# Moving layer-norm statistics on VectorE and writing out the last two blocks of a fused AdaLN + MoE kernel

## The diff under test

On VectorE `ln1_stats(i + 2)` moves behind two output tiles and the copy of the transposed rows. On ScalarE `xn_norm(i + 1)` moves ahead of two gate tiles. On TensorE `out_proj` waits for `s_lo` only ahead of the passes that read it, `fc` waits for each quarter of `rT`, and `spread_rstd` waits for the inverse root itself. The loop of stages ends with stage 7; stages 8 and 9 are written out in another order. In stage 7 VectorE computes the inverse root for x1 of block 6 (`chain_x1_before_last`), block 6's rows go to a second buffer (`h2x_last`, now in `front_f`) and are turned ahead of block 7's output projection, x1 of block 7 is added on VectorE, and the transfer of block 7's x1 to the output is issued behind its scatters. The list lengths are read ahead of the waits for the complete lists.

```diff
-        h2x_last = r_sb[:, :, 0:RW]
+        h2x_last = front_f[:, 2 * SUB * D:2 * SUB * D + SUB * RW].rearrange("p (j c) -> p j c", j=SUB)
...
# SyncE, ahead of the experts
+            def lists_complete():
+                sp.wait_ge(S["row_stored"], 16 * NB)
+                sp.wait_ge(S["filled"], 16 * NE)
+                sp.wait_ge(S["scattered"], 16 * 2 * SUB * NB)
...
-            experts(sp, expert)
+            experts(sp, expert, lists_complete)
...
# GpSimd, behind its loop
             run(pool, body)
+            add_x1(NB - 2)
+            h2_rows(NB - 2, h2x_last)
+            payload(NB - 2, h2x_last)
+            scatter(NB - 2, h2x_last)
+            payload(NB - 1, h2x)
+            scatter(NB - 1, h2x)
+            add_x1(NB - 1)
...
# ScalarE, in body
+                if pre:
+                    xn_norm(i + 1)
+                if front:
                     gate(i, 0)
                     gate(i, 1)
-                if pre:
-                    xn_norm(i + 1)
...
             run(act, body)
+            xn2_norm(NB - 2, 0)
+            xn2_norm(NB - 2, 1)
+            keep_rstd(NB - 1)
+            silu_u(NB - 1, 0)
+            silu_u(NB - 1, 1)
+            s_hi(NB - 1)
+            h2T_hi(NB - 2)
+            router_tanh(NB - 2)
+            xn2_norm(NB - 1, 0)
+            xn2_norm(NB - 1, 1)
+            h2T_hi(NB - 1)
+            router_tanh(NB - 1)
...
# VectorE, in body
-                if pre2:
-                    ln1_stats(i + 2)
                 if mid:
                     o_tile(i - 1, 0)
                     o_tile(i - 1, 1)
                     ln2_stats(i - 1, 0)
                 if route:
                     h2T_lo(i - 2)
+                if pre2:
+                    ln1_stats(i + 2)
...
-                if mid and not front:
-                    chain(i)
+                if isinstance(i, int) and i == NB - 1:
+                    chain_x1_before_last()
...
             run(dve, body)
+            b = NB - 1
+            u_scale(b, 0)
+            u_scale(b, 1)
+            s_lo(b, 0)
+            s_lo(b, 1)
+            h2T_lo(b - 1)
+            for j in range(2):
+                o_tile(b, j)
+                x1_last(b, j)
+                ln2_stats(b, j)
+            top2(b - 1)
+            for j in range(2, SUB):
+                o_tile(b, j)
+                x1_last(b, j)
+            for j in range(2, SUB):
+                ln2_stats(b, j)
+            ln2_aggr(b)
+            chain_x1_last()
+            slots(b - 1)
+            h2_last(b)
+            h2T_lo(b)
+            top2(b)
+            slots(b)
...
# TensorE, out_proj
-                if j == 0:
-                    pe.wait_ge(S["s_lo"], (b + 1) * KD)
...
                 for k in range(KI):
                     three(pe, ps, (rT[:, 0, k, t], rT[:, 1, k, t]),
                           (out_w[:, 0, k * D:(k + 1) * D], out_w[:, 1, k * D:(k + 1) * D]), False, False)
+                if j == 0:
+                    pe.wait_ge(S["s_lo"], (b + 1) * KD)
...
             run(pe, body)
+            spread_rstd(NB - 1)
+            turn_h2(NB - 2)
+            out_proj(NB - 1, 0, False)
+            out_proj(NB - 1, 1, False)
+            logits(NB - 2)
+            out_proj(NB - 1, 2, False)
+            out_proj(NB - 1, 3, False)
+            ranks(NB - 2)
+            turn_h2(NB - 1)
+            logits(NB - 1)
+            ranks(NB - 1)
```

More of the change, by code:

```diff
@@ L38 @@
 NEWTON = 3
+LN_STEPS = 4 + 3 * NEWTON
 MASKED = -3.0e38
@@ L272, in adaln_kernel @@
         H_BANK, G_BANK, OUT_BANK = (0, 1, 2, 0), (1, 2, 1, 2), (7, 0, 1, 0)
+        OUT_BANK_LAST = (0, 1, 2, 0)
         ST = 2 * SUB * NE + NE
@@ L285, in adaln_kernel @@
         STAGES = [(i, 0 <= i < NB, 0 <= i - 1 < NB, 0 <= i - 2 < NB, i + 1 < NB, i + 2 < NB)
-                  for i in range(NB + 2)]
+                  for i in range(NB)]
         def run(eng, body):
@@ L308, in wait_alone, with experts @@
             eng.nop().then_inc(S["wait_passed"], 1)
-        def experts(eng, expert):
+        def experts(eng, expert, lists_complete=None):
             for e in range(NE):
@@ L316, in experts @@
                 n = eng.value_load(tab_nt[0:1, e:e + 1], min_val=1, max_val=MAXT - 2)
+                if e == 0 and lists_complete:
+                    lists_complete()
                 expert(e, first, n)
@@ L368, in body @@
                     sp.wait_ge(S["row_done"], b * SUB + SUB)
[L369 to L373, removed]
+                    sp.dma_start(rows_of(moe_acc, b), h2x[:, :, 0:D]).then_inc(S["row_stored"], 16)
+                    sp.dma_start(rt_row[:, :, :].rearrange("p r d -> p (r d)"),
+                                 mod_bc(b + 1, 1, 3)).then_inc(S["rt_loaded"], 16)
                 if isinstance(i, int) and i == 2:
@@ L378, in _ @@
             run(sp, body)
+            sp.wait_ge(S["x1_done"], (NB - 1) * SUB)
+            sp.dma_start(xr[:, :, :], rows_of(x_rows, NB - 1)).then_inc(S["xr_loaded"], 16)
+            sp.dma_start(ga_row[:, :], mod_bc(NB - 1, 0, 1)).then_inc(S["ga_loaded"], 16)
+            sp.wait_ge(S["row_done"], (NB - 1) * SUB)
+            sp.dma_start(rt_row[:, :, :].rearrange("p r d -> p (r d)"), mod_bc(NB - 1, 1, 3))\
+                .then_inc(S["rt_loaded"], 16)
+            sp.dma_start(rows_of(moe_acc, NB - 2), h2x_last[:, :, 0:D]).then_inc(S["row_stored"], 16)
+            sp.wait_ge(S["row_done"], NB * SUB)
+            sp.dma_start(rows_of(moe_acc, NB - 1), h2x[:, :, 0:D]).then_inc(S["row_stored"], 16)
             sp.wait_ge(S["fill_rows_ready"], 1)
@@ L404, in expert @@
                     load_meta(row)
+            def lists_complete():
+                sp.wait_ge(S["row_stored"], 16 * NB)
+                sp.wait_ge(S["filled"], 16 * NE)
+                sp.wait_ge(S["scattered"], 16 * 2 * SUB * NB)
             sp.wait_ge(S["tables_ready"], 1)
-            sp.wait_ge(S["scattered"], 16 * 2 * SUB * NB)
-            sp.wait_ge(S["row_stored"], 16 * NB)
-            sp.wait_ge(S["filled"], 16 * NE)
-            experts(sp, expert)
+            experts(sp, expert, lists_complete)
             total = sp.value_load(tab_g0[0:1, NE:NE + 1], min_val=1, max_val=MAXT - 2)
@@ L483, in scatter, with add_x1, h2_rows @@
                             in_=rows[:, j, :], in_offset=None).then_inc(S["scattered"], 16)
+            def add_x1(b):
+                wait_alone(pool, S["x1_done"], (b + 1) * SUB)
+                wait_alone(pool, S["beta_stored"], (b + 1) * 16)
+                pool.dma_start(rows_of(out_rows, b), x1[:, :, :], accum_op=ALU.add).then_inc(S["x1_stored"], 16)
+            def h2_rows(b, rows):
+                pool.wait_ge(S["rt_loaded"], (b + 1) * 16)
+                for j in range(SUB):
+                    pool.wait_ge(S["xn2_done"], b * SUB + j + 1)
+                    pool.tensor_tensor(rows[:, j, 0:D], xn2[:, j, :], rt_row[:, 0, :], ALU.mult)\
+                        .then_inc(S["h2_step"], 1)
+                    pool.wait_ge(S["h2_step"], b * SUB + j + 1)
+                    pool.tensor_tensor(rows[:, j, 0:D], rows[:, j, 0:D], rt_row[:, 1, :], ALU.add)\
+                        .then_inc(S["row_done"], 1)
             def body(i, front, mid, route, pre, pre2):
@@ L487, in body @@
                     b = i - 2
[L489 to L493, removed]
+                    add_x1(b)
                     if not (isinstance(b, int) and b == 0):
                         pool.wait_ge(S["row_stored"], b * 16)
[L497 to L506, removed]
+                        pool.wait_ge(S["scattered"], b * (32 * SUB))
+                    h2_rows(b, h2x)
                 if mid:
@@ L510, in body @@
                 if route:
-                    rows = h2x if mid else h2x_last
-                    payload(i - 2, rows)
-                    scatter(i - 2, rows)
+                    payload(i - 2, h2x)
+                    scatter(i - 2, h2x)
             pool.wait_ge(S["b2_loaded"], 16)
@@ L637, in xn2_norm @@
                 if half == 0:
-                    act.wait_ge(S["ln_ready"], b + 4)
+                    act.wait_ge(S["ln_ready"], b + 5 if isinstance(b, int) and b == NB - 1 else b + 4)
                     if not (isinstance(b, int) and b == 0):
@@ L644, in xn2_norm, with h2T_hi, router_tanh @@
                         .then_inc(S["xn2_done"], 1)
+            def h2T_hi(b):
+                for k in range(KD):
+                    act.wait_ge(S["h2T_ps"], b * KD + k + 1)
+                    act.activation(h2T[:, 0, k, :], bank[6 + k][:, :], ACT.Copy).then_inc(S["h2T_hi"], 1)
+            def router_tanh(b):
+                act.wait_ge(S["mask_done"], b + 1)
+                if not (isinstance(b, int) and b == 0):
+                    act.wait_ge(S["payload"], b * 5)
+                act.activation(tanh_w[:, :], dlt[:, :], ACT.Tanh, scale=0.5).then_inc(S["weights_done"], 1)
             def mixer_weights_hi():
@@ L687, in body @@
                     h_hi(i, 3)
+                if pre:
```

(128 more changed lines are left out.)

## The computation

```python
h = _layernorm(x) * (1 + ca) + sa
x = x + ga * attn(h)        # in_proj -> grouped conv * silu(gate) -> layernorm -> fc, silu -> cproj -> + residual -> out_w
h = _layernorm(x) * (1 + cb) + sb
# MoE with top-2 routing; relu(h W1 + b1) W2 + b2, weighted, summed, then a layernorm of (h + sum)
x = x + gb * ffn(h)
```

## The kernel as it stood

| | before |
|---|---|
| median of 3 runs | 897.2 us (896.1 to 899.52) |
| the profiled execution, its own time | 898.54 us |
| its span | 896.3 us |
| mean granted TensorE clock | 0.902 of full speed |
| PE / DVE / ACT / POOL busy, share of the span | 82% / 59% / 39% / 44% |
| 307.0 to 345.3 us (stage 6): PE busy, granted clock | 37.01 us, 0.96 |
| 382.3 to 447.7 us (stages 8 and 9, lists): PE busy, granted clock | 18.20 us, 0.60 |
| 447.7 to 896.3 us (experts and end): PE busy, granted clock | 396.59 us, 0.95 |

### One profiled run, no edit

One profiled execution on the slowest core, in us unless ns is written; L12 is line 12 of the kernel. 1 busy time (PEld: TensorE's weight loads), 2 busy tenths in 40 slices (PEclk: granted clock), 3 DMA queues, 4 the chain that ended last, 5 costly groups with the idle time before them and its releaser, 6 DMA issues.

```text
span 896.3 us, 18370 instructions
## 1 busy us (share of the span) xinstructions
PE 730.8 (82%) x6372; PEld 554.6 (62%) x6372; DVE 527.6 (59%) x1258; ACT 351.7 (39%) x694; POOL 394.4 (44%) x482
## 2 busy tenths in 40 slices
PE   6468997789797999961099999999999999999800
PEld 3144554355555565541088789988888998899700
DVE  5655455747474766746265775555775555755564
ACT  4224262625362645223053453334433333533344
POOL 1200123426262655546525545555555555555521
PEclk9779998889898999885599999999999999999955
DMA  8340407523244343224843553232552332333388
GB/s 279 81 75 0 102 3 213 157 83 102 82 101 84 99 114 84 87 52 108 253 123 50 142 139 50 47 47 48 142 141 47 47 47 47 48 60 48 82 239 148
DMA packets 76906, 87.41 MB, mean 98 GB/s; under 512 B 16168, under 2 KB 67640, under 8 KB 76736
## 3 DMA queue, kind: packets, MB, share of 16 engines
q1 hardware_dynamic: 48576, 45.44, 18.0%
q0 software_dynamic: 19104, 26.75, 17.7%
q10 hardware_dynamic: 9184, 14.68, 5.0%
HBM read 53.45 MB, written 37.59 MB: 102 GB/s over the span
## 4 chain that ended last, share of the span: by engine, by line
PE 61%; DVE 13%; ACT 9%; DMA 8%; issue 5%; POOL 2%; DVEq 0%; SPq 0%; ACTq 0%; POOLq 0%
PE bank L279 17%; PE bank L280 17%; PE bank L281 17%; PE bank L1317 3%; DMA front_pool<-in_x 2%; DMA moe_sum<-y_w,idcur 2%; PE bank L1526 2%; DVE r_sb L881 2%; DVE weight_pool L1050 1%; ACT front_pool L586 1%; POOL expert_lists L481 1%; PE bank L1393 1%; ACT xn L642 1%; ACT rT L613 1%; ACT sq L618 1%
## 5 line engine op out<-in xcount | busy, mean ns | idle before, releaser
L751 ACT ACTIVATE r_sb<-bank,b1c 128x256 f32<-128x256 f32 x288 | 119.4, 473 | 235.2 <-PE bank L281 227.4
L558 POOL DMA_INDIRECT moe_sum<-y_w,idcur x72 | 118.9, 1651 | 166.7 <-DVE y_w L1214 147.4
L279 PE MATMUL bank<-xmT,weight_pool 128*128 128x256 f16 x400 | 109.9, 275 | 1.6 <-DVE xmT L1186 1.6
L280 PE MATMUL bank<-xmT,weight_pool 128*128 128x256 f16 x400 | 109.8, 274 | 0.0
L281 PE MATMUL bank<-xmT,weight_pool 128*128 128x256 f16 x400 | 109.8, 274 | 0.0
L279 PE MATMUL bank<-weight_pool,rT 128*128 128x256 f16 x400 | 109.1, 273 | 0.1
L281 PE MATMUL bank<-weight_pool,rT 128*128 128x256 f16 x400 | 109.0, 273 | 0.0
L280 PE MATMUL bank<-weight_pool,rT 128*128 128x256 f16 x400 | 109.0, 273 | 0.0
L1203 DVE TENSOR_TENSOR rT<-r_sb,rT 128x512 f16<-128x512 f32 x144 | 100.4, 697 | 5.0
L1201 DVE CAST rT<-r_sb 128x512 f16<-128x512 f32 x144 | 62.9, 437 | 60.9 <-ACT r_sb L751 57.9
L461 POOL TENSOR_TENSOR x<-tmp,front_pool 128x256 f32<-128x256 f32 x32 | 23.0, 726 | 152.3 <-DVE tmp L908 152.3
(11 more groups left out here) (259 smaller groups left out, 1786.1 us busy)
## 6 DMA issues: line engine op xcount, KB each, us to landing
xm<-expert_lists SPq DMA_DIRECT2D x37, 256.0 KB
front_pool<-in_x SPq DMA_DIRECT2D x16, 512.0 KB, 3.7
weight_pool<-in_W1T ACTq DMA_DIRECT2D x7, 1024.0 KB, 5.0
weight_pool<-in_W2T ACTq DMA_DIRECT2D x7, 1024.0 KB, 8.6
out_x<-modulation_rows SPq DMA_DIRECT2D x8, 512.0 KB, 10.6
out_x<-x POOLq DMA_DIRECT2D x8, 512.0 KB, 6.0
moe_sum<-h2x SPq DMA_DIRECT2D x7, 512.0 KB, 4.8
expert_lists<-filler SPq DMA_DIRECT2D x8, 264.0 KB, 4.0
```

Source lines behind the costliest of these rows:

```text
L279: pe.matmul(ps, sh, mh, start=first, stop=False)
L280: pe.matmul(ps, sh, ml, start=False, stop=False)
L558: pool.indirect_dma_start(out=moe_acc, out_offset=bass.IndirectOffsetOnAxis(ap=idcur[:, j:j + 1], axis=0), in_=y_w[:, j, :], in_offset=Non ...
L751: act.activation(hf[:, c, :], bank[c // 2][:, (c % 2) * T:(c % 2 + 1) * T], ACT.Relu, bias=b1c[:, e * KF + c:e * KF + c + 1], scale=1 / WS)\
```

## On the chip

Run time went down by 1.1%.

The changed kernel takes 887.31 us (median of 4 runs, 885.85 to 888.68), the kernel before 897.04 us beside it. The ratio of the two is 0.9887, 95% interval 0.9861 to 0.9913: faster by 1.1%. I had predicted 871 us, 864 to 881. The direction was right, the time lies outside the range, and of 26 us only 10 came.

What follows compares the result with a forecast made beforehand. TensorE sets the pace, stopped in four stages for VectorE's first output tile, held behind x's load. Sum: 897.2 - 19.5 (four stages) - 1.5 (stage 1, silu wait) - 5 (drain) = 871 us, range 864 to 881.

Steps and rivals of the forecast that it cites:

- the prediction's terms up to there: Pipeline before the drain: 19.5 us from four stages and 1.5 us from stage 1 and silu wait, less 2 in stage 7.
- The load starts 2 us earlier, because the normalisation now precedes two gates: ScalarE, pipeline stages: x's load starts some 2 us earlier, so it should have landed when VectorE asks for it.
- 4.9 us back in four stages, 19.5 us in all: Four pipeline stages held up by x's statistics: of 5.7 us a stage, 4.9 return, four times, 19.5 us.
- Stage 1, and the later wait for the silu half, give 1.5 us: Stage 1 and the output projection's later wait for the silu half: together perhaps 1.5 us gained.
- The moved statistics delay the convolution's products by 0.8 us a stage: VectorE, between row copy and top 2: of about 1.8 us of statistics, an estimated 0.8 us delays the convolution's products.
- The added root in stage 7 costs 2 us: Stage 7: the inverse root of block 6's x1 moves in from the drain and costs 2 us there.
- The drain gives 6 us net of that, of which the sum took 5: Drain: earlier turned rows, GpSimd adds off the path, early list lengths: 6 us net, 5 counted for losses of clock.
- It ends slower, near 903 us, if VectorE is the limit: Pipeline stages: moved statistics and added root delay top 2 and the convolution, near 903 us; chance of slower 0.02.

Runs made afterwards that it cites:

- With stops of 1.3 us: The changed kernel with ScalarE's order alone put back (two gate tiles, then the normalisation of x), first output tile still waiting for the gate: 867.62 us, ratio 0.9635.

## Afterwards

### Why the prediction was wrong

The prediction's reading of the kernel before was right: four of the stages were held up because VectorE stood before the statistics of x for a load that had just been asked for, with every output tile behind them. With the statistics moved alone, the kernel takes 866.57 us where the kernel before took 900.65 on the same chip, a ratio of 0.9618, better than the whole change (0.9887). The cause of the missing gain is another: **the change made the first output tile of each stage wait for a gate tile that it has no use for, and put 2 us of normalisation in front of that gate on ScalarE.** TensorE's seven new waits sum to 18.5 us, stage 6 grew from 38.2 to 41.0 us, and with that wait taken from the first tile, and nothing else changed, the ratio fell from 0.9887 to 0.9611.

Taken of the 897.04 us of the kernel before, that ratio is an estimated 862 us, below the range of 864 to 881. So the sum was off beside this fault too: without that wait the last copy of the inverse roots came 30.7 us earlier than in the kernel before, where the prediction's terms up to there make 19, and the drain behind it gave 2.4 us, where they make 7 to 8.

Point by point:

- *The load starts 2 us earlier, because the normalisation now precedes two gates: good.* This is the step that failed. I asked what the earlier normalisation frees and put the later gates at no cost; with the first output tile waiting for one of them, they cost TensorE 18.5 us of waits. I also took the output projection's edit as a wait moved down, without reading what the removed branch left behind: an `elif` chain in which the first tile had its own case, and now falls into the last one. And the early load wasn't needed: with only the statistics moved, VectorE waited for it for 2.0 us in all, 0.81 us at most. It came 1.0 us earlier and not 2 (issued 7.93 us behind the copy of the inverse roots in place of 8.90).
- *4.9 us back in four stages, 19.5 us in all.* The mechanism was right, the size too small. With only the statistics moved, stages 2 to 5 took 153.9 us together in place of 183.5, so they gave 29.6 us. The waits removed at the transposes sum to 19.6 us; TensorE's matmuls in these four stages were busy for 11.4 us less besides (154.7 us before, 143.3 with the move), though they were the same. What I left out was thus the clock: over the 6.3 us behind each of the four stops the granted clock was 0.51 to 0.68, and in stage 5 the same matmuls were busy for 37.71 us where 35.20 are enough. (Stage 3 before had a second slow stretch, 0.74 and 0.71 from 210.6 to 216.8 us, so not all of the 11.4 us lies directly behind the stops.) The comparison with stage 6 hid it, because stage 6 (38.2 us, clock 0.96) had a slow stretch of its own. The Trainium skill tells of such a pattern in "TensorE: Matmul & The Clock Gate", section "HAM oscillation — how this bites in real kernels": a wait for data throttles the array again and the work behind it starts cold. This trace agrees, with matmuls of 0.42 us behind the stop of stage 5 and 0.27 us later on.
- *Stage 1, and the later wait for the silu half, give 1.5 us.* With only the statistics moved, stage 1 fell from 39.9 to 36.2 us, so it alone gave 3.7: its wait of 1.9 us went, and its matmuls were busy for 1.7 us less. The later wait for the silu half gave little, and moving it brought the fault. With only the statistics moved, TensorE waited 2.2 us in all for that half and 5.2 us for `rT`, which the fc and the projection read; in the changed kernel without the gate wait there is no such wait for the silu half, but 6.8 us for `rT`.
- *The moved statistics delay the convolution's products by 0.8 us a stage.* Too much: in the changed kernel stage 5, with statistics, took 41.13 us and stage 6, without them, 41.00, and with the gate wait gone they took 37.83 and 37.73.
- *The added root in stage 7 costs 2 us.* About right: stage 7 took 38.90 us in the changed kernel without the gate wait, and 37.22 us in the kernel with only the statistics moved, both at a granted clock of 0.91. The two kernels differ in other edits as well, so these 1.7 us aren't the root's alone for certain.
- *The drain gives 6 us net of that, of which the sum took 5.* It gave 1.3 us between the last copy of roots and the first expert matmul, so nothing net of the 1.7 us in stage 7. Block 6's scatters began 1.5 us earlier, the last scatter was issued 2.8 us earlier, and with the list lengths read ahead the load of expert rows started 4.0 us earlier (54.56 us behind the copy in place of 58.58). Then that load took 5.89 us in place of 3.19, as the 512 KB transfer of x1, which the change moved behind the scatters, ran beside it. With that transfer issued ahead of block 6's scatters the load took 3.31 us, though the time of the whole kernel (ratio 0.985, 0.9822 to 0.9878) doesn't show the gain clear of noise. "DMA: Bandwidth & Descriptors" of the Trainium skill, section "Issuing engines are not separate DMA queues", says that transfers of different engines interleave on the same 16 DMA engines; the trace agrees, with 2.6 us more for the load beside that transfer.
- *It ends slower, near 903 us, if VectorE is the limit.* No run showed that: without the gate wait stages 5 and 6 fell to 37.8 and 37.7 us with the same work on VectorE.

What of the change is worth having beside the moved statistics isn't resolved: the change without the gate wait has 0.9611 (0.9587 to 0.9636), the statistics alone 0.9618 (0.9599 to 0.9636). In their profiles the change's drain was 2.8 us shorter (62.2 us from the last copy of roots to the first expert matmul, against 64.9), and stages 3, 4, 5 and 7 were 2.1, 0.7, 0.9 and 1.7 us longer.

### What to carry to other kernels

When a wait is moved out of a chain of `if` and `elif`, write down for each case which semaphores it waits for before and after: the case whose branch is gone inherits another one. When an instruction is put forward on an in-order engine, look for who waits for what it passes, not only for who gains. And when several edits go in at once, look at a stage that should not have changed at all: here stage 6, 2.8 us longer, pointed to a fault before any experiment.

### What the runs showed of the hardware

With a stop of TensorE of 5.0 us stage 5 was 6.9 us longer than without it: the granted clock was 0.61 over the 6.3 us behind the stop, and 2.5 us more matmul time went into the stage. Behind the three stops of 4.3 to 5.4 us in stages 2 to 4 it was 0.51 to 0.68. A stop of 3.2 us at the first output tile wasn't followed by a slow stretch at once: directly behind it the clock was 1.00 (first row below), but in the last part of the same stage, some 24 us later, it was 0.80. That late stretch isn't shown to be the stop's doing. The kernel without any such stop had one as well (0.50 from 269.00 to 272.10 us, in its stage 5), with 0.95 in stages 5 and 6 and TensorE busy for 36.75 and 36.78 us. With stops of 1.3 us the clock was 1.00 throughout stages 4 to 6. So the absence of a wait alone doesn't secure the full clock; what decides it here is open. Two windows of the changed kernel's stage 5 (columns as in the windows above):

```profile
260.80:274.60 13.80, 13.79 (x136) 10.54 (x140) 8.10 (x31) 2.62 (x6) 2.74 (x4) 1.00 0.76 133
...
285.20:293.65 8.45, 8.45 (x38) 4.23 (x39) 4.86 (x19) 2.62 (x6) 4.13 (x4) 0.80 0.60 123
```

And the slow stretch in stage 5 of the kernel without the gate wait:

```profile
269.00:272.10 3.10, 3.10 (x9) 1.17 (x8) 2.57 (x12) 0.00 (x0) 2.80 (x3) 0.50 0.26 93
```
